# Within-chunk products in four column groups, and a new order of steps on all engines

**Trace summary.** One profiled execution on the slowest core, in us unless ns is written; L12 is line 12 of the kernel. 1 busy time (PEld: TensorE's weight loads), 2 busy tenths in 40 slices (PEclk: granted clock), 3 DMA queues, 4 the chain that ended last, 5 costly groups with the idle time before them and its releaser, 6 DMA issues. The chain is left out here.

```text
span 2100.7 us, 49785 instructions
## 1 busy us (share of the span) xinstructions
PE 2055.6 (98%) x15714; PEld 1759.5 (84%) x15714; DVE 1751.8 (83%) x3813; ACT 1797.6 (86%) x4276; POOL 1632.8 (78%) x1753
## 2 busy tenths in 40 slices
PE   6899999999999999999999999999999999999998
PEld 5678888888888888888888888888888888888885
DVE  6888888888888888888888888888888888888873
ACT  5788898888988888988889988889988889988883
POOL 3567887778887788887778887788877778877787
PEclk9899999999999999999999999999999999999999
DMA  4222222221222221221222222222222222222210
GB/s 159 77 82 60 86 84 67 72 92 59 87 79 65 80 92 59 87 75 59 89 81 69 87 67 64 92 78 73 87 67 64 92 72 79 87 67 65 82 54 24
DMA packets 152197, 160.94 MB, mean 77 GB/s; under 512 B 15129, under 2 KB 134529, under 8 KB 151937
## 3 DMA queue, kind: packets, MB, share of 16 engines
q1 hardware_dynamic: 150160, 157.63, 24.0%
q10 hardware_dynamic: 1776, 0.12, 0.1%
HBM read 139.88 MB, written 17.83 MB: 75 GB/s over the span
## 5 line engine op out<-in xcount | busy, mean ns | idle before, releaser
L1615 DVE SCALAR_TENSOR_TENSOR feat<-pa,cw,feat 128x512 f32<-128x512 f32 x567 | 424.1, 748 | 59.9 <-ACT feat L967 49.6
L2471 PE MATMUL pe<-e_hi,h_hi 128*128 128x512 f32 x1024 | 457.9, 447 | 3.2 <-ACT ex L1113 1.9
L2471 PE MATMUL pe<-e_hi,h_lo 128*128 128x512 f32 x1024 | 402.2, 393 | 0.0
L2471 PE MATMUL pe<-e_lo,h_hi 128*128 128x512 f32 x1024 | 400.0, 391 | 0.0
L2471 PE MATMUL pa<-h_hi,w_hi 128*128 128x260 f32 x1260 | 370.5, 294 | 2.9 <-DVE feat L1615 2.6
L1030 ACT ACTIVATE lm<-lm,e3in 128x128 f32<-128x128 f32 x1024 | 322.3, 390 | 47.3 <-DMA lm<-cs_rows 47.2
L2471 PE MATMUL pa<-h_lo,w_hi 128*128 128x260 f32 x1260 | 355.5, 282 | 0.0
L2471 PE MATMUL pa<-h_hi,w_lo 128*128 128x260 f32 x1260 | 354.7, 281 | 0.0
L1040 ACT ACTIVATE lm<-lm,lndt 128x128 f32<-128x128 f32 x1024 | 325.8, 393 | 0.8
L561 POOL TENSOR_TENSOR ex<-ex 128x512 f32<-128x512 f32 x128 | 165.1, 1289 | 169.2 <-ACT ex L1113 169.1
L1797 DVE SCALAR_TENSOR_TENSOR eacc<-pe,wg,eacc 128x256 f32<-128x256 f32 x512 | 244.3, 477 | 33.4 <-PE pe L2471 19.0
(11 more groups left out here) (187 smaller groups left out, 5436.9 us busy)
## 6 DMA issues: line engine op xcount, KB each, us to landing
lm<-cs_rows SPq DMA_DIRECT2D x128, 512.0 KB, 4.4
ebc<-cs_rows SPq DMA_DIRECT2D x256, 128.0 KB, 3.7
xin<-_attn_hidden_states_dram SPq DMA_DIRECT2D x32, 512.0 KB, 4.1
xres<-_attn_hidden_states_dram SPq DMA_DIRECT2D x128, 128.0 KB, 3.3
out_dram<-x SPq DMA_DIRECT2D x128, 128.0 KB, 3.1
gz<-in_L_wmod_dram SPq DMA_DIRECT2D x2, 512.0 KB, 8.9
ex<-in_L_ffn_expert_w_dram SPq DMA_DIRECT2D x1, 1024.0 KB, 10.2
x<-in_L_ffn_expert_w_dram SPq DMA_DIRECT2D x1, 1024.0 KB, 12.3
```

The costliest lines, as they stand in the source:

```text
L1615: dve.scalar_tensor_tensor(out=acc, in0=proj_bank(x, i)[:, :, 1 + j:1 + j + HT], scalar=cw[:, f, j:j + 1], in1=acc, op0=ALU.mult, op1=ALU. ...
L2471: return pe.matmul(o, lhsT=l, rhs=r, start=start, stop=stop, skip_group_check=True)
```

**Timings so far.**

- time, median of 3: 2103.02 us (2099.47 to 2104.77)
- profiled execution, own time: 2102.47 us
- its span: 2100.7 us
- TensorE matmul busy: 2055.6 us (98%), 15,714 records
- ScalarE busy: 1797.6 us (86%)
- VectorE busy: 1751.8 us (83%)
- GpSimd busy: 1632.8 us (78%)
- TensorE busy in 0 to 60 / 60 to 120 / 2040 to 2100 us: 42.55 / 51.26 / 50.29 us
- mean granted TensorE clock: 0.993

**Task.**

```python
zxbcdt = hidden_states @ W_in                       # z 512, x 512, B 128, C 128, dt 8
xBC = silu(causal_dwconv(xBC, conv_w, conv_b))
diff = dA_cs[:, :, :, None, :] - dA_cs[:, :, None, :, :]
Lmat = where(causal, exp(diff), 0.0)
scores = einsum('bcihn,bcjhn->bcijh', Cc, Bc) * Lmat
y_diag = einsum('bcijh,bcjhp->bcihp', scores, xt)   # the within-chunk products
...
x = x + ga * mamba(h)
x = x + gb * sum_e weights[:, e] * (h2 @ expert_w[e] + expert_b[e])
```

**Patch.** Each head's matmul is cut into two of 32 columns of weights, so that a tile has 16 matmuls that go round the four quarters of the bank. The operands, the results and the semaphores are the same:

```diff
                 for h in range(NH):
-                    half = slice(h % 2 * HD, (h % 2 + 1) * HD)
-                    last = mm_(py[half, 0, h // 2 * P:(h // 2 + 1) * P], xt[:, h * HD:(h + 1) * HD], lm[:, x.j, h], True, True)
+                    for c in range(0, HD, 32):
+                        part = slice(h % 2 * HD + c, h % 2 * HD + c + 32)
+                        last = mm_(py[part, 0, h // 2 * P:(h // 2 + 1) * P], xt[:, h * HD + c:h * HD + c + 32], lm[:, x.j, h], True, True)
                 last.then_inc(S["ydiag"], 1)
```

And the lists of steps of all five engines are in a new order, in prologue, loop and most of the epilogue. No step of work is added or taken away. The order was chosen as the best mean over play-throughs of a schedule in which whole engines run some per cent off. TensorE's prologue, as an example:

```diff
             do(ft0, pe, 0)
             do(ft1, pe, 0)
+            gate_rows(pe)
             do(ft2, pe, 0)
-            gate_rows(pe)
             modulation_late(pe)
+            do(ft3, pe, 0)
             do(cs_, pe, 0)
-            do(ft3, pe, 0)
+            gates_first(pe)
+            do(hT_, pe, 4)
             do(ft4, pe, 0)
             do(ft5, pe, 0)
-            do(z_, pe, 0)
-            do(z_, pe, 2)
-            gates_first(pe)
-            do(G_, pe, 0)
-            do(xT_, pe, 0)
-            do(hT_, pe, 4)
-            do(yoff_, pe, 0)
             do_mix(mix, pe, -2)
             do_mix(mix2, pe, -2)
+            do(z_, pe, 0)
+            do(xT_, pe, 0)
+            do(hT_, pe, 6)
+            do(G_, pe, 0)
+            do(yoff_, pe, 0)
+            do(z_, pe, 2)
             do(state_, pe, 0)
-            do(hT_, pe, 6)
             do(ydiag_, pe, 0)
+            do(xT_, pe, 1)
+            do(ft0, pe, 4)
             do(G_, pe, 1)
-            do(xT_, pe, 1)
             do(yoff_, pe, 1)
             do(ydiag_, pe, 1)
-            do(ft0, pe, 4)
             do(wout_, pe, 0)
```

and the middle of its loop, with the loop's first rounds now written out up to the same tile:

```diff
-                do(e3_, pe, n - 14)
-                do(e0, pe, n - 13)
-                do(G_, pe, n - 7)
                 do(xT_, pe, n - 7)
                 do(e1, pe, n - 13)
+                do(G_, pe, n - 7)
+                do(z_, pe, n - 6)
+                do(e3_, pe, n - 13)
                 do(yoff_, pe, n - 7)
-                do(z_, pe, n - 6, T)
+                do(e0, pe, n - 13)
                 do(ydiag_, pe, n - 7)
+                do(h2T_, pe, n - 10)
+                do(wout_, pe, n - 8)
+                do(state_, pe, n - 7)
+                do(ft0, pe, n - 4)
                 do(e2, pe, n - 13)
```

More of the change, by code:

```diff
@@ L378, in _ @@
             do(load_xin, sp, 16)
+            do(load_L, sp, 11)
+            do(store, sp, 0)
+            do(store, sp, 1)
             do(load_xres, sp, 8)
[L381 to L399, removed]
@@ L414, in _ @@
[L414 to L426, removed]
+            do(load_E, sp, 10)
@@ new lines, in _ @@
+            do(load_E, sp, 11)
+            do(load_xres, sp, 9)
+            do(store, sp, 2)
+            do(put_cs, sp, 12)
+            do(load_xres, sp, 10)
+            do(load_L, sp, 12)
+            do(load_xres, sp, 11)
+            do(store, sp, 3)
+            do(load_L, sp, 13)
+            do(load_E, sp, 12)
+            do(load_xin, sp, 20)
+            do(load_E, sp, 13)
+            do(load_xres, sp, 12)
+            do(store, sp, 4)
+            do(load_L, sp, 14)
+            do(load_L, sp, 15)
@@ new lines, in _ @@
+            do(load_E, sp, 14)
+            do(load_E, sp, 15)
+            do(load_xres, sp, 13)
+            do(put_cs, sp, 16)
+            do(store, sp, 5)
+            do(load_L, sp, 16)
+            do(load_E, sp, 16)
+            do(load_L, sp, 17)
+            do(load_xres, sp, 14)
+            do(store, sp, 6)
+            do(load_xin, sp, 24)
+            do(store, sp, 7)
+            do(load_xres, sp, 15)
+            do(load_E, sp, 17)
+            do(load_L, sp, 18)
+            do(load_L, sp, 19)
@@ new lines, in _ @@
+            do(store, sp, 8)
+            do(load_E, sp, 18)
+            do(load_xres, sp, 16)
+            do(store, sp, 9)
+            do(load_E, sp, 19)
+            do(load_xres, sp, 17)
+            do(store, sp, 10)
+            do(load_xres, sp, 18)
+            do(put_cs, sp, 20)
+            do(load_L, sp, 20)
+            do(load_E, sp, 20)
+            do(load_L, sp, 21)
+            do(load_xres, sp, 19)
+            for n in range(20, NTILE + 0, T):
+                do(load_xin, sp, n + 8)
+                do(load_xres, sp, n)
+                do(load_L, sp, n + 2)
+                do(store, sp, n - 9)
+                do(load_E, sp, n + 1)
+                do(load_L, sp, n + 3)
+                do(store, sp, n - 8)
+                do(load_E, sp, n + 2)
+                do(load_E, sp, n + 3)
+                do(load_xres, sp, n + 1)
+                do(load_xres, sp, n + 2)
+                do(store, sp, n - 7)
+                do(store, sp, n - 6)
+                do(put_cs, sp, n + 4)
+                do(load_L, sp, n + 4)
+                do(load_xres, sp, n + 3)
+                do(load_L, sp, n + 5)
+                do(load_E, sp, n + 4)
@@ L592, in _ @@
             do(n_lo, pool, 0)
+            do(halo, pool, 0)
             do(n_lo, pool, 2)
+            do(n_ve, pool, 4)
             e_second(pool, 0)
+            do(n_rstd, pool, 4)
+            do(n_lo, pool, 4)
             e_second(pool, 1)
-            e_second(pool, 2)
[L597 to L606, removed]
+            do(xd_, pool, 0)
+            do(scd_, pool, 0)
+            do(xs_, pool, 0)
+            do(y2_, pool, 0)
+            do(n_lo, pool, 6)
+            do(halo, pool, 4)
+            do(xd_, pool, 1)
+            do(xs_, pool, 1)
+            e_second(pool, 2)
             do(y2_, pool, 1)
-            do(xs_, pool, 1)
             do(scd_, pool, 1)
@@ L657, in _ @@
[L657 to L664, removed]
+            do(h2lo_, pool, 2)
+            do(exb_, pool, 0)
+            do(eall_, pool, 0)
+            do(xd_, pool, 7)
+            do(og_, pool, 0)
+            do(x2r_, pool, 5)
+            do(y2_, pool, 7)
+            do(xs_, pool, 7)
+            do(ve2_, pool, 4)
@@ L676, in _ @@
             do(xs_, pool, 8)
             do(y2_, pool, 8)
+            do(og_, pool, 1)
+            do(rs_, pool, 6)
             do(xd_, pool, 9)
+            do(x2r_, pool, 6)
+            do(out_, pool, 1)
             do(exs_, pool, 2)
+            do(scd_, pool, 9)
+            do(x2r_, pool, 7)
+            do(xs_, pool, 9)
+            do(exb_, pool, 2)
+            do(h2lo_, pool, 4)
             do(ve2_, pool, 6)
-            do(exb_, pool, 2)
             do(rstd2_, pool, 6)
-            do(xs_, pool, 9)
@@ new lines, in _ @@
+                do(rs_, pool, n - 8)
+                do(x2r_, pool, n - 8)
+            do(xs_, pool, NTILE - 10)
+            do(y2_, pool, NTILE - 10)
+            do(xd_, pool, NTILE - 9)
+            do(n_rstd, pool, NTILE - 4)
+            do(x2r_, pool, NTILE - 11)
+            do(eall_, pool, NTILE - 17)
+            do(og_, pool, NTILE - 17)
+            do(out_, pool, NTILE - 17)
+            do(h2lo_, pool, NTILE - 14)
+            do(y2_, pool, NTILE - 9)
+            do(xs_, pool, NTILE - 9)
@@ L806, in _ @@
-            do(x2r_, pool, NTILE - 8)
             do(out_, pool, NTILE - 14)
             do(exb_, pool, NTILE - 13)
+            do(rs_, pool, NTILE - 8)
+            do(x2r_, pool, NTILE - 8)
+            do(xs_, pool, NTILE - 6)
+            do(y2_, pool, NTILE - 6)
+            do(xd_, pool, NTILE - 5)
+            do(x2r_, pool, NTILE - 7)
             do(eall_, pool, NTILE - 13)
+            do(og_, pool, NTILE - 13)
+            do(out_, pool, NTILE - 13)
+            do(h2lo_, pool, NTILE - 10)
@@ L1177, in _ @@
-            do(si2, act, 0)
-            do(gzs, act, 0)
-            do(La, act, 0)
-            do(Lb, act, 0)
-            do(gzs, act, 2)
-            gates_first(act)
+            do(si0, act, 0)
+            do(ca4, act, 0)
+            do(n_h, act, 4)
+            wo_first(act, 3)
+            do(ca5, act, 0)
+            do_mix(mixe, act, -2)
+            do(La, act, 0)
+            do(si1, act, 0)
+            gates_first(act)
+            do(Lb, act, 0)
+            do(si2, act, 0)
+            do(decays, act, 0)
@@ L1207, in _ @@
             do(La, act, 3)
-            do(xt_, act, 2)
             do(exp_u, act, 4)
-            do(ca1, act, 4)
+            do(ln_w, act, 4)
             do(Lxa, act, 3)
+            do(ca2, act, 4)
+            do(si0, act, 4)
+            do(csT_rows, act, 4)
+            do(xt_, act, 3)
             do(Lb, act, 3)
-            do(si0, act, 4)
-            do(ca2, act, 4)
+            do(ln_dt, act, 4)
+            do(ca3, act, 4)
+            do(yhi_, act, 2)
+            do(bt_, act, 3)
@@ L1232, in _ @@
-            do(ca5, act, 4)
-            do(sq_, act, 3)
-            do(h2, act, 0)
-            do(si1, act, 4)
-            do(si2, act, 4)
-            do_mix(mixe, act, 2)
-            do(La, act, 5)
+            do(si1, act, 4)
+            do(ca4, act, 4)
+            do(La, act, 4)
+            do(Lb, act, 4)
+            do(Lxa, act, 4)
+            do(ca5, act, 4)
+            do(n_h, act, 8)
```

(250 more changed lines are left out.)

1397 lines of the change are left out of this document (591 added, 806 removed).

**Predicted.** The prediction took TensorE to bound the kernel, busy 65.00 of 65 us mid-run. From 2103 us it took 1 us for the products and 3 us for the fill, giving 2099 us, range 2087 to 2110 us.

**After the run.** The edit cost 1.2% of the run time.

The changed kernel takes 2128.34 us (median of 4, 2126.27 to 2128.65) against 2103.89 us for the kernel before in the same comparison: a ratio of 1.0118, 95% interval 1.0101 to 1.0136. It is 24 us slower, outside the range that was given.

The account below looks back on a forecast made before the run.

Parts of the forecast that it names:

- the finer products cost nothing and bring at most 2 us: Within-chunk products, 32 records of 32 columns instead of 16: 0 to -0.02 us a tile, 0 to -2 us over 128 tiles.
- There the order can give back a few us at most: Steady-state loop: TensorE's longest named wait sums to 4.3 us in 1900 us, so the new order gains a few us at most.
- The way to the other side: Loop: consumer too close behind producer, 0.3 us wait per tile, 27 rounds of four: about 2131 us; slower had chance 0.19.
- 2 to 5 us back in the fill: Start of the run, TensorE 26 us idle in the first 120 us: the new order wins back 2 to 5 us.
- The filler between the first tiles' small products: Fill: z projection and next group's first projection placed between dependent products; shortens TensorE idle time, except the chain through other engines.
- Nothing at the end: End of the run: no gain, because its order is kept.

**Why the prediction was wrong.**

Forecast: 2099 us, in 2087 to 2110. Measured: 2128.3 us, 24 us slower than the kernel before.

**The main cause** is the new order of VectorE's list at one place of the loop. It puts four small operations on 128x32 elements (the step sizes dt), with two larger ones, ahead of or between the three convolution taps whose last one TensorE's cumulative-sum products (cs) wait for; and at that place GpSimd has a row of operations, during which up to three of the four take 0.6 to 0.8 us instead of 0.18. TensorE, which bounds the kernel, then starts cs late by up to 1 us, and the products behind cs, which hang on a later step of the same list, later still. A round of four tiles takes 63.99 us instead of 63.36, 17.8 us in 28 rounds; the two delays sum to 18.8 us in them. Only 8.2 us show as open waits for the taps, up to 0.8 us each; most of the rest is hidden under overlapping matmul records. With two steps of that one list moved back behind the taps the changed kernel took 2113.1 us, and 15.9 of the 17.8 us came back. With three steps moved the other way in the kernel before, the same 28 rounds grew by 24.5 us, and the kernel took 2134.8 us. The order on all engines without the split products took 2138.0 us, so the loss is the order's.

**That the finer products cost nothing and bring at most 2 us** held in the old order. It was priced from a neighbour that already had that form (32 records of 32 columns in 1.01 us), and they took 1.01 us. The split alone made 2102.9 us against 2102.4, with an interval of 0.1% on each side. Halving the columns and doubling the number of products was a draw here. Within the new order the split kernel was some 10 us faster than the one without it (2128.3 and 2138.0 us), for which the prediction had no term. The Trainium skill, TensorEngine Tiling (Array Packing), Available Configurations, gives two tiles of 128x64 or four of 128x32 when all 128 rows are used. If they work side by side, half the price for twice the number follows, and the trace agrees, 1.02 us and 1.01 us.

**"There the order can give back a few us at most"** is the step that failed. It read the loop as full (65.00 of 65.00 us busy, the longest named wait 4.3 us in 1900) and concluded that little could be gained, which no run contradicts. But it entered the loop into the sum as zero, although in a loop with hardly any idle time a new order has much more to lose than to win, and the order of four other engines had changed as well. Its term for the loop should have been a loss of unknown size: measured, 17.8 us. The way to the other side that the prediction described, a consumer too close behind its producer, with 0.3 us of wait for each of four tiles in a round, is in kind what happened, at 0.64 us a round instead of 1.2 and at one place of the round. It was given too small a chance. What the diff did show, and the prediction didn't look at, was VectorE's list: the dt step and others had moved ahead of the taps, with cs on TensorE as far behind the projection that the taps work on as before (three blocks of expert products and two small steps).

**"2 to 5 us back in the fill"** failed too. Up to the cs products of the fourth group it took 5.3 us longer, 1.4 us of which is expert work that now stands ahead of those products and 0.9 us the late start of cs in the loop's first round. The busy time of TensorE tells little here: in the first 120 us it is 92.6 us after and 93.8 us before, and with the split products alone it is 92.8 us at an unchanged time. What the trace does show is two waits of 4.2 and 3.0 us on ScalarE's copy of the B features (`bt`), at 67.5 and 121.6 us. The traces of the new order without the split products and with the taps moved back have both of them as well; the kernel before and the one with the split alone have neither. The filler between the first tiles' small products was there, but waits on ScalarE stood in other places and were longer. The granted clock is not it: with the taps moved back it is 0.89 and 0.94 in the first two stretches of 60 us as in the kernel before, and the fourth group's cs still starts at 212.3 us against 207.0. That these two waits are the loss is not shown: no run changed the fill.

**"Nothing at the end"** was off by 3.1 us, or 4.5 us for the same work, as six expert products moved from behind the last group's cs products to ahead of them. Only TensorE's last 31 steps kept their order, which is not the whole end. In the last 123 us TensorE waits 1.5 us for the gate weights of VectorE (0.6 us before) and 1.5 us for a product of GpSimd (no such wait before). This too is read and not tested. Fill and end, 8.4 us in all, make up most of what was left when the two steps were moved back (2113.1 against 2102.4 us).

**The holding.** That a small operation is held means here that it takes 0.35 us or more and ends with a GpSimd operation; where it isn't held it takes about 0.18 us. In the last 29 rounds none of the 116 small dt operations took over 0.35 us in the kernel before, 55 did in the changed one. How late cs starts goes by it: with none or one held in a round cs was late by 0.08 to 0.09 us, which is there also when nothing waits; with two 0.31 to 0.45 us, with three 0.92 to 1.04 us. The place alone, with 0.7 to 1.3 us for the four, fits into the slack; the place with two or three held does not. This is read from rounds of one kernel, not from a run that changed the holding alone. Over the whole run after 200 us, 112 operations on 128x32 elements in the dt and decay steps took 0.35 us or more, and all 112 ended within 0.06 us of the end of a GpSimd operation. The Trainium skill, SBUF — State Buffer, Who interferes with whom, says that a VectorE instruction with two SBUF inputs contends with a GpSimd instruction that reads SBUF, and that the shared ports are an exclusive lock, where whoever issues first keeps the other out. The trace agrees for the operations with two inputs; the third of the four, with a single SBUF input, was held as well (24 times, for up to 0.77 us). Holding costs only where something waits: 57 of the 112 are two operations of the decay step, which are held in nearly every round of the kernel with the taps moved back too, and its rounds are 63.43 us. With three GpSimd steps moved away from the four operations cs was late by 0.09 us at most, but a wait of over 5 us a round appeared elsewhere and the kernel took 2331.7 us, so that run does not settle it.

**Left open:** why the new order with the old products is 10 us slower than with the split ones (2138.0 us; 66 of the small operations are held there, not 55, which goes with 4.5 us in the loop), and the causes within fill and end.

**What to carry to other kernels.**

When the bounding engine has hardly any idle time in the loop, a new order of steps has little to win there: price it as a possible loss, and read the lists of the other engines in the diff, step by step, at the places whose results the bounding engine takes last. Keep chains of short VectorE operations behind, not ahead of, what the bounding engine waits for, and out of stretches where GpSimd works without a break: each link lost up to 0.6 us here. To find a loss that a busy engine hides, compare the time from one mark to the next, round by round, and not the busy share. For a matmul split to more column groups, look for a neighbour with that form and read its start-to-start time; here the price stayed the same.

**What the runs showed of the hardware.**

A 0.18 us VectorE operation on 128x32 elements took 0.35 to 0.77 us in the changed kernel when it began while a GpSimd operation on 128x256 elements was under way, and ended with it; in none of the seven traces, after 200 us, did one run unheld that began more than 0.02 us behind the start of a GpSimd operation on 128x256 or 128x512 elements and over 0.3 us ahead of its end. Beside GpSimd operations on 128x2 elements 25 ran unheld in the kernel before. Each link of a dependent chain can be held again, as GpSimd starts its next operation in the gap between two links (0.73, 0.66 and 0.77 us in a row). The larger taps, with one input in PSUM, are not held: all 519 of the changed kernel after 200 us took 0.72 to 0.75 us, beside GpSimd work or not. And such holding goes by phase: in one kernel, with one order, the same four operations took from 0.73 to 2.34 us from round to round.
